# One network input completed in PSUM by TensorE, and attention blocks moved among small layers

## What was changed

The copy of the shared product goes from the U bank into a second PSUM bank in place of SBUF, and TensorE adds Y with its sign turned (`wy` is made negative) onto that copy, so V is complete in PSUM without a subtraction on VectorE. V stays in banks 1, 3, 5 and 7 until the second cycle scales it into `Vs`, and everything else goes round in banks 0, 2, 4 and 6. In cycles one and two VectorE reads V from PSUM, and some neighbouring multiplies and adds over 512 elements become one over 1024. Attention blocks 0 and 1 of tile k + 1 go before and after `layer3(k, 2)`, ahead of blocks 2 to 7. On ScalarE the cast of the next tile goes behind the two GELUs of layer two. Before the first tile four plain matmuls write the V banks once.

```diff
     for k in range(NT):
         if k > 0:
-            place(("a", k, 0), 0)
-            place(("a", k, 1), 1)
-            place(("a", k, 2), 5)
-            place(("a", k, 3), 6)
-        place(("l2", k, 1, 0), 2)
-        place(("l2", k, 1, 1), 3)
-        place(("l3", k, 1), 4)
-        place(("l4", k, 1), 7)
+            place(("a", k, 1), r[1])
+        place(("l2", k, 1, 0), r[2])
+        place(("l2", k, 1, 1), r[3])
+        if k > 0:
+            place(("a", k, 2), r[0])
+        place(("l3", k, 1), r[2])
+        place(("l4", k, 1), r[3])
+        if k > 0:
+            place(("a", k, 3), r[1])
+        r = r[2:] + r[:2]
         if k + 1 < NT:
             for j in range(4):
-                place(("u", k + 1, j), 2 * j)
+                place(("u", k + 1, j), r[j])
                 place(("v", k + 1, j), 2 * j + 1)
+            place(("l2", k + 1, 0, 0), r[0])
+            place(("l2", k + 1, 0, 1), r[1])
+        place(("l2", k, 2, 0), r[2])
...
             def snap(k, j):
                 act.wait_ge(s_sh, 4 * k + j + 1)
-                if k >= 2:
-                    act.wait_ge(s_uv, 4 * (k - 1) + j + 1)
-                bank = pb[slot[("u", k, j)][0]]
-                act.activation(out=shared(k)[:, 2 * j:2 * j + 2, :], in_=bank[:].rearrange("p (c t) -> p c t", c=2),
+                if k >= 1:
+                    act.wait_ge(s_vr, 4 * (k - 1) + j + 1)
+                act.activation(out=pb[slot[("v", k, j)][0]][:], in_=pb[slot[("u", k, j)][0]][:],
                                func=AF.Copy).then_inc(s_snap, 1)
...
                 if k >= 1:
                     evict(k, 0)
                     evict(k, 1)
-                    if k + 1 < NT:
-                        cast_x(k + 1)
                 gelu2(k, 1, 0)
                 gelu2(k, 1, 1)
+                if 1 <= k < NT - 1:
+                    cast_x(k + 1)
                 gelu3(k, 1)
...
-            def v_part(k, j):
-                b, before, _ = slot[("v", k, j)]
-                if k >= 1:
-                    dve.wait_ge(s_pre, 8 * (k - 1) + 4 + j + 1)
-                dve.wait_ge(s_snap, 4 * k + j + 1)
-                dve.wait_ge(s_full[b], before + 1)
-                dve.tensor_sub(out=Vs[:, 2 * j:2 * j + 2, :], in0=shared(k)[:, 2 * j:2 * j + 2, :],
-                               in1=pb[b][:].rearrange("p (c t) -> p c t", c=2)).then_inc(s_uv, 1)
...
                 mul(0)
-                for j in range(4):
-                    if j + 1 < 4:
-                        mul(j + 1)
-                    add(j)
+                mul(1)
+                mul(2)
+                add(0, 2)
+                mul(3)
+                add(2, 1)
+                add(3, 1)
...
+                def v_mul(j):
+                    if k >= 1:
+                        dve.wait_ge(s_pre, 8 * k)
                     dve.tensor_mul(out=Vs[:, 2 * j:2 * j + 2, :], in0=pair(be2),
-                                   in1=Vs[:, 2 * j:2 * j + 2, :]).then_inc(s_pm, 1)
+                                   in1=halves(pb[slot[("v", k, j)][0]])).then_inc(s_vr, 1)
...
+                v_mul(0)
+                v_mul(1)
+                u_mul(0, 2)
+                v_mul(2)
+                v_mul(3)
+                add(0, 2)
+                u_mul(2, 1)
+                u_mul(3, 1)
+                add(2, 1)
+                add(3, 1)
...
                 if k + 1 < NT:
                     scan(k + 1)
-                    for j in range(4):
-                        v_part(k + 1, j)
...
             def y_net(k, j):
-                bank, full = empty(("v", k, j))
+                b = slot[("v", k, j)][0]
+                pe.wait_ge(s_snap, 4 * k + j + 1)
                 x = xnb[k % 2]
-                product(bank, j, [(wy[:, n, :], x[:, c, 2:TT + 2]) for n, c in enumerate((0, 1, 6, 7))]
-                        ).then_inc(full, 1)
+                product(pb[b], j, [(wy[:, n, :], x[:, c, 2:TT + 2]) for n, c in enumerate((0, 1, 6, 7))],
+                        first=False, whole_bank=True).then_inc(s_full[b], 1)
...
-                cut = [0, 4, 5, 6] if k + 1 < NT else [0, 4, 4, 4]
+                cut = [2, 4, 5, 6] if k + 1 < NT else [2, 4, 4, 4]
...
                 layer2_half(k, 2, 1)
                 if k + 1 < NT:
                     layer4(k + 1, 0)
+                    attention(k + 1, 0)
                 layer3(k, 2)
+                if k + 1 < NT:
+                    attention(k + 1, 1)
                 layer4(k, 2)
```

More of the change, by code:

```diff
@@ L73, in build_nc @@
     held[6] = ("z", 0)
-    place(("mr", 0), 4)
-    place(("mr", 1), 5)
+    place(("mr", 0), 0)
+    place(("mr", 1), 7)
     for j in range(4):
-        place(("u", 0, j), (2 * j) % 6)
-        place(("v", 0, j), (2 * j + 1) % 6)
+        place(("u", 0, j), (0, 2, 4, 0)[j])
+        place(("v", 0, j), 2 * j + 1)
     place(("l2", 0, 0, 0), 2)
[L80 to L84, removed]
+    place(("l2", 0, 0, 1), 4)
@@ L85, in build_nc @@
+    place(("l3", 0, 0), 0)
+    place(("l4", 0, 0), 2)
+    place(("a", 0, 0), 4)
+    place(("a", 0, 1), 0)
+    place(("a", 0, 2), 2)
     place("gz", 4)
-    place("g1", 5)
+    place("g1", 0)
     place("g2", 6)
-    place("g3", 7)
+    place("g3", 4)
+    place(("a", 0, 3), 2)
+    r = (0, 2, 4, 6)
     for k in range(NT):
         if k > 0:
-            place(("a", k, 0), 0)
-            place(("a", k, 1), 1)
-            place(("a", k, 2), 5)
-            place(("a", k, 3), 6)
-        place(("l2", k, 1, 0), 2)
-        place(("l2", k, 1, 1), 3)
-        place(("l3", k, 1), 4)
-        place(("l4", k, 1), 7)
+            place(("a", k, 1), r[1])
[8 more added lines that the diff above has]
+        r = r[2:] + r[:2]
@@ L99, in build_nc @@
         if k + 1 < NT:
             for j in range(4):
-                place(("u", k + 1, j), 2 * j)
+                place(("u", k + 1, j), r[j])
                 place(("v", k + 1, j), 2 * j + 1)
+            place(("l2", k + 1, 0, 0), r[0])
+            place(("l2", k + 1, 0, 1), r[1])
+        place(("l2", k, 2, 0), r[2])
         if k + 1 < NT:
[L104 to L107, removed]
+            place(("l3", k + 1, 0), r[0])
@@ L108, in build_nc @@
+        place(("l2", k, 2, 1), r[3])
         if k + 1 < NT:
-            place(("l3", k + 1, 0), 4)
-        place(("l3", k, 2), 5)
-        if k + 1 < NT:
-            place(("l4", k + 1, 0), 6)
-        place(("l4", k, 2), 7)
+            place(("l4", k + 1, 0), r[1])
+            place(("a", k + 1, 0), r[0])
+        place(("l3", k, 2), r[2])
+        place(("l4", k, 2), r[3])
     with ExitStack() as ctx:
@@ L172, in build_nc @@
         Zb = sb("Zb", [P, NCH * TT], F32)
-        Ss = sb("Ss", [P, NCH * TT], F32)
         xsum = sb("xsum", [P, 4, TT], BF16)
@@ L178, in build_nc @@
         gw1b = sv_[1][:].bitcast(BF16).rearrange("p (c m) -> p c m", c=NCH)
-        ring = [xr[0], xr[1], Zb, Ss, xn[2]]
+        vs_flat = Vs[:].rearrange("p c t -> p (c t)")
+        ring = [xr[0], xr[1], Zb, vs_flat, xn[2]]
         z_sb = scanb[:, 0, :]
@@ L189, in bl @@
         def bl(t):
-            return t[:].rearrange("p (b f) -> p b f", b=2)
+            return t[:, :].rearrange("p (b f) -> p b f", b=2)
         def by_tile(t):
             return t[:].rearrange("p (t b) -> p t b", b=2)
-        def shared(k):
-            return pre[:].rearrange("p a b t -> p (a b) t") if k == 0 else ct(Ss)
         s_small = sem("s_small")
@@ L249, in build_nc @@
         s_ku = sem("s_ku")
-        s_uv = sem("s_uv")
+        s_vr = sem("s_vr")
         s_h1 = [sem(f"s_h1_{i}") for i in range(3)]
@@ L278, in emptied @@
                 return s_ku, 4 * k + key[2] + 1
-            if kind == "v":
-                return s_uv, 4 * k + key[2] + 1
             if kind == "l2":
@@ L296, in ring_load @@
                     sync.wait_ge(s_z, i - 4)
-                sync.dma_start(out=ring[i % 5][:], in_=xr_h[i]).then_inc(s_rl[i % 5], 16)
+                sync.dma_start(out=ring[i % 5][:, :], in_=xr_h[i]).then_inc(s_rl[i % 5], 16)
             def x_load(k):
@@ L668, in normalise @@
                     x4 = xn[k % 3][:].rearrange("p (c b q) -> p c b q", c=NCH, b=2)
-                    dve.wait_ge(s_full[4 + k], slot[("mr", k)][1] + 1)
-                    mr4 = pb[4 + k][:].rearrange("p (b s q) -> p b s q", b=2, s=2)
+                    bank, before, _ = slot[("mr", k)]
+                    dve.wait_ge(s_full[bank], before + 1)
+                    mr4 = pb[bank][:].rearrange("p (b s q) -> p b s q", b=2, s=2)
                     dve.wait_ge(s_x[k % 3], 16)
@@ L719, in scale_w, with halves @@
                 w.then_inc(s_wc, 1)
+            def halves(bank):
+                return bank[:].rearrange("p (c t) -> p c t", c=2)
             def pair(t):
@@ L735, in mul, with add @@
                 def mul(j):
-                    n = 8 * k + j
-                    dve.wait_ge(s_uv, 4 * k + j + 1)
+                    b, before, _ = slot[("v", k, j)]
+                    dve.wait_ge(s_full[b], before + 1)
```

(58 more changed lines are left out.)

## What the kernel has to compute

```python
xn = layernorm(x)
# retention: a scan over time, a matrix, a convolution over 5 tokens
S = scan(s -> a*s + (1-a)*xn)
s = S @ W.T + b + depthwise_conv5(xn) + conv_b
# three cycles of a small network whose output turns the channels
gf = global_net(mean over tokens of xn)
out = xn
for _ in range(3):
    h = gelu(out @ w1 + b1); h = gelu(h @ w2 + b2); h = gelu(h @ w3 + b3)
    tf = sigmoid(h @ w4 + b4)                 # one number for each token
    coupling = 0.1 + range * (0.7*gf + 0.3*tf - 0.5) * 2
    out = out + coupling * twist(out)         # [p_r, -p_i, -o_r, o_i]
x = x + s * silu(out)
```

## Where the time went without the edit

| | |
|---|---|
| time, median of 3 runs | 776.28 us (775.99 to 776.66) |
| the profiled execution, its time and span | 778.61 us and 776.9 us |
| spans of the 8 cores | 770.1 to 776.9 us |
| busy: TensorE, VectorE, ScalarE | 639.4, 640.8, 541.0 us |
| share of the chain that ended last: TensorE, VectorE, ScalarE | 74%, 9%, 6% |
| granted TensorE clock, 300 to 400 us | 0.98 |

### Its profile

One profiled execution on the slowest core, in us unless ns is written; L12 is line 12 of the kernel. 1 busy time (PEld: TensorE's weight loads), 2 busy tenths in 40 slices (PEclk: granted clock), 3 DMA queues, 4 the chain that ended last, 5 costly groups with the idle time before them and its releaser, 6 DMA issues.

```text
span 776.9 us, 16257 instructions; the slowest of 8 cores (770.1 to 776.9 us)
## 1 busy us (share of the span) xinstructions
PE 639.4 (82%) x5536; PEld 528.1 (68%) x5536; DVE 640.8 (82%) x996; ACT 541.0 (70%) x1084; POOL 69.4 (9%) x112
## 2 busy tenths in 40 slices
PE   0345575789899999999998999899989998999860
PEld 0133353578787878888787878787878787878640
DVE  1698564388979897989898989898989899988857
ACT  0015511487979796979697969796979697969662
POOL 5000000000101010101010100110010101010000
PEclk9968885799999999999999999999999999999985
DMA  8996992302352535363636362536354535440622
GB/s 145 316 268 205 291 215 69 55 16 66 65 163 63 163 68 164 62 169 64 169 56 173 60 176 56 157 75 163 68 138 95 151 82 130 103 109 2 164 54 109
DMA packets 28240, 95.50 MB, mean 123 GB/s; under 512 B 2304, under 2 KB 16640, under 8 KB 19200
## 3 DMA queue, kind: packets, MB, share of 16 engines
q0 software_dynamic: 4896, 35.13, 25.3%
q1 hardware_dynamic: 23264, 59.33, 22.7%
HBM read 67.68 MB, written 16.81 MB: 109 GB/s over the span
## 4 chain that ended last, share of the span: by engine, by line
PE 74%; DVE 9%; ACT 6%; issue 5%; DMA 5%; DVEq 0%; ACTq 0%; SPq 0%
PE pb L983 21%; PE pb L949 19%; PE pb L1017 15%; PE pb L1020 9%; PE pb L997 5%; DMA xr<-x_n 5%; DVE bnst L628 3%; PE pb L1005 2%; ACT h L477 2%; DVE scanb L706 1%; ACT h L483 1%; PE pb L929 1%; ACT h L470 1%; DVE wtsb L717 0%; ACT L435 0%
## 5 line engine op out<-in xcount | busy, mean ns | idle before, releaser
L983 PE MATMUL pb<-h,w2b 128*128 128x256 bf16 x1536 | 182.1, 277 | 8.4 <-ACT h L470 8.0
L983 PEld LDWEIGHTS pb<-h,w2b 128*128 128x128 bf16 x1536 | 151.6, 99 | 31.9 <-issue 12.2
L1017 PE MATMUL pb<-svb,wtsb 128*128 128x256 bf16 x1024 | 142.8, 286 | 1.1 <-issue 0.5
L1017 PEld LDWEIGHTS pb<-svb,wtsb 128*128 128x128 bf16 x1024 | 103.3, 102 | 21.6 <-issue 5.3
L470 ACT ACTIVATE h<-pre,svec_s 128x256 bf16<-128x256 f32 x256 | 110.1, 513 | 0.5 <-DVE pre L747 0.3
L1020 PE MATMUL pb<-xnb,diag 128*128 128x256 bf16 x640 | 96.3, 283 | 0.0
L477 ACT ACTIVATE h<-pb,svec_s 128x256 bf16<-128x256 f32 x192 | 83.5, 509 | 13.6 <-PE pb L983 11.8
L497 ACT ACTIVATE sret<-pb,bsum 128x256 f32<-128x256 f32 x128 | 53.1, 466 | 46.2 <-PE pb L1020 46.2
L706 DVE TENSOR_TENSOR_SCAN scanb<-a_s,carry,xn 128x256 f32<-128x256 f32 x128 | 83.8, 724 | 0.0
L1020 PEld LDWEIGHTS pb<-xnb,diag 128*128 128x128 bf16 x640 | 64.7, 101 | 10.4
L483 ACT ACTIVATE h<-pb,svec_s 128x256 bf16<-128x256 f32 x96 | 41.6, 500 | 41.0 <-PE pb L997 41.0
(11 more groups left out here) (123 smaller groups left out, 936.8 us busy)
## 6 DMA issues: line engine op xcount, KB each, us to landing
xr<-x_t POOLq DMA_DIRECT2D x15, 1024.0 KB, 8.3
y_t<-xr SPq DMA_DIRECT2D x15, 1024.0 KB, 3.8
xn<-MR SPq DMA_DIRECT2D x14, 1024.0 KB, 4.9
xn<-x_t POOLq DMA_DIRECT2D x14, 1024.0 KB, 8.1
xr<-x_n SPq DMA_DIRECT2D x7, 1024.0 KB, 21.3
sret<-w_ret_t SPq DMA_DIRECT2D x4, 1024.0 KB, 29.1
MR<-scr_stats SPq DMA_DIRECT2D x14, 256.0 KB, 3.9
xn<-x_t SPq DMA_DIRECT2D x3, 1024.0 KB, 23.7
```

The source lines that it names most:

```text
L983: i = pe.matmul(out=bank[:, m * TT:(m + 1) * TT], lhsT=w2b[:, cc, e * P:(e + 1) * P], rhs=h1[c == 0][:, cc, :], start=(cc == 0), stop=(cc ...
L1017: pe.matmul(out=o, lhsT=wtsb[:, c, e * P:(e + 1) * P], rhs=svb[:, c, :], start=(c == 0), stop=False)
```

## Expected

TensorE was taken to set the pace at 39.3 us a tile; of 3.2 us not at full speed, some 2.0 us back after new waits, times 15 tiles, gives 30 us: 776.3 becomes 746 us, range 735 to 762.

## On the chip

Run time went down by 3.9%.

The changed kernel takes 746.93 us (median of 4 runs, 745.15 to 748.0) against 776.47 us (775.99 to 778.02) before: a ratio of 0.9614, with 0.9591 to 0.9637 as the 95% interval.

What follows compares the result with a forecast made beforehand.

Steps and rivals of the forecast that it cites:

- filling TensorE's waits with attention: Third network's last small layers: two of attention's eight output blocks, 26 matmuls or 2.9 us of needed work, go into TensorE's waits.
- 3.2 us a tile: Steady tile: about 3.2 of 39.3 us is not matmul at full speed; some 2.0 us was expected back.
- a slow group behind them: Attention group after the small layers' pause: can run slow, 1.67 us for 8 matmuls where the pitch asks for 0.89.
- The new waits: TensorE in the changed tile: two waits set against the gain, estimated at 0.6 us and another 0.5 us.
- 0.6 for the first cycle's second layer: First cycle's layer two: starts sooner than ScalarE can finish its inputs, an estimated wait of 0.6 us.
- 0.5 for the bank that waits for U's copy: Third network's second layer: with V holding four banks it waits for U's copies, another 0.5 us.
- VectorE's slack: VectorE before the second cycle: waits 3.20 us for the tanh; slack needed as TensorE's tile shrinks, subtractions' departure keeps VectorE below TensorE.
- 15 tiles of 2.0 us: Steady part: some 2.0 us back in each of 15 tiles gives 30 us, so 776.3 becomes 746.
- start and tail: Kernel's start and tail, outside the steady tiles: claimed to move little.
- The other side: Four banks too few, ScalarE's copies 3 us behind, TensorE waiting longer for banks: about 785 us; chance of slower 0.08.

## Looking back

### Why the prediction was right, and which terms were not

**The outcome and its main cause.** Forecast were 746 us from filling TensorE's waits with attention; measured were 746.93 us. The main cause is this filling: with the order alone changed (two attention blocks moved among the last small layers of the third cycle's network, a cast and a wait moved to suit), V still subtracted on VectorE, the kernel took 740.44 us against 776.95, and with V in PSUM alone it took 783.48 us. The new order is the whole gain, and V in PSUM gave 6.5 us of it back.

**What the waits were made of.** The forecast counted 3.2 us a tile that were not matmuls at full speed, as waits of 1.11 and 0.72 us and a slow group behind them, and sized them together. Both are there. With matmuls of no use in the same place the clock stayed at 1.00, every tile behind the first took 38.5 to 38.7 us where the kernel before has tiles of 38.5 and 40.1, and the kernel took 765.0 us. So the clock is 12 us, and the other 24.5 us of the order's gain came of waits filled with work that has to be done anyway. In a tile at full clock that is 1.7 us, 38.5 to 36.8: TensorE's idle time fell from 2.0 to 0.7 us, and its busy time, for the same matmuls, from 36.51 to 36.06 us.

**The new waits.** Forecast were 1.1 us a tile: 0.6 for the first cycle's second layer, which would start sooner than ScalarE finishes its GELUs, and 0.5 for the bank that waits for U's copy. Measured were 1.06 us a tile, but the parts lie otherwise. The bank waited 0.40 us. The first cycle's second layer waited only 0.18 to 0.20 us in most tiles. The larger wait for a GELU, 0.42 us, fell on the second cycle's second layer, which the forecast didn't name; it starts sooner because two attention blocks ahead of it are gone. In the steady tiles the first cycle's wait shows with neither part of the change alone. The timeline puts it down to VectorE's new order, though no run tested that by itself: ScalarE sat idle for 0.5 us a tile until VectorE's first sum for the third network came (less than 0.2 us where one of the two parts was left out), and its later GELUs were late for the next layer. With the bank list turned so that only the wait for U's copy went, a tile took 36.94 us on average in place of 37.43, and the kernel 738.34 us.

**VectorE.** The forecast said that VectorE's slack would be needed as the tile shrinks, and that the subtractions' departure keeps it below TensorE. This step fell. With the subtractions kept, VectorE was busy for 35.60 of 36.8 us, nearly full, and the tile was still shorter than with V in PSUM. What it cost was a wait of about 0.36 us a tile for the edge values of the convolution, behind VectorE's normalising; V in PSUM has in its place the waits for the bank and for the first cycle's GELU, 0.40 and about 0.2 us.

**The sum.** Forecast were 15 tiles of 2.0 us; it was thirteen intervals of 2.0 us and a first one of 4.15 us, 30.2 us, and start and tail moved by a microsecond at most, as forecast. The size of a tile's gain was right. That the whole came within 1 us was partly luck: the forecast counted one tile more than there are intervals, and the first interval made up for it, where TensorE had waited 2.0 us for a subtraction, as in no other. The order's larger gain (36.5 us) and the cost of the four banks (6.5 us) were both in the sum, but the forecast didn't see that the second part of the change was a loss by itself.

**The other side**, 785 us if four banks are too few, did not come: ScalarE's copies fell 0.40 us behind, not 3. How the 785 was added up the forecast doesn't say. Without the new order, though, four banks alone do make the kernel slower, by 6.5 us, with a bank wait of only 0.33 us a tile.

### What to carry to other kernels

Where the engine that sets the pace waits in a chain of small dependent steps, look for work of a neighbouring tile whose inputs are ready by then, and check two things in the rows: who else is late once the tile is shorter, and what the clock does behind the pause. A change made of two parts should be timed in parts, for here one part, the order, gained 36.5 us and the other, V in PSUM, lost 6.5. Relief of an engine that only kept up brought almost nothing here, and the buffers given away for it cost time; which bank a step takes next is worth a look at who empties it last.

### What the runs showed of the hardware

Two pauses of the same make, 12 matmuls in 3.8 us, were followed once by a granted clock of 0.59 over 4.2 us, a mix of 1.2 and 2.4 GHz, and once by 1.00. In the kernel before, slow and fast tiles took turns from 347 us on, and ahead of that slow ones came in pairs; in the kernel with V in PSUM and the old order they came in pairs throughout. Matmuls whose results nobody reads kept the clock at 1.00 and took 12 us off.

ScalarE's copy of 128x512 values took 608 ns from PSUM to SBUF and 580 ns from PSUM to PSUM. The Trainium skill's page "ScalarE: Activation LUTs", section "Step-by-step: what each stage is for", says that ScalarE writes PSUM faster than SBUF, and that this is only of use where TensorE doesn't need most of PSUM. The trace agrees with the first, 28 ns less for each of four copies in a tile. On the second, TensorE waited 0.40 us for a bank in each tile when V held four of the eight, but no longer when the list of the other four was turned.

VectorE's multiply of 128x512 fp32 values took 681 ns (median) with one operand in PSUM and 685 ns with both in SBUF: V's place made no difference to it.
